# Cross statistics: four key copies into diagonal blocks against one copy and four SBUF transfers

## What was changed

The integer keys of batches 1 to 7 are copied from the turn bank once, to a tile of 128 rows (k_rows), and SyncE starts four transfers from there that write the four diagonal blocks. The scores of a batch wait for these transfers. The turns move from the places 1, 2, 3 (keys, queries, queries) to 2, 3, 5, with the shifted queries at 4 and 6 as before, and within a step they stand behind the first exponent product instead of at the end. The load of the feed-forward weights is issued behind the last batch's transfers, and the semaphores of the ended phases are cleared first.

```diff
--- before.py
+++ after.py
@@ -1368,7 +1368,7 @@
             unit_step = [u // 2 for u in range(len(units))]
             TOGETHER, LAG = 2, 6
             products = lambda g: [[(u, a) for u in (2 * g, 2 * g + 1) for a in range(2)]]
-            shift_tiles, shift_places, turn_places = [(0, 1, 2), (3, 4)], [4, 6], [1, 2, 3]
+            shift_tiles, shift_places, turn_places = [(0, 1, 2), (3, 4)], [4, 6], [2, 3, 5]
         U, GROUPS = len(units), len(units) // TOGETHER
         units_at = {}
         for i in range(B):
@@ -1416,6 +1416,9 @@
         first_filled = P.event("first_filled", 0).sem
         first_read = {kind: P.event(f"first_{kind}_read", 0).sem for kind in "kq"}
         turn_filled, turn_read = P.event("turn_filled", 0).sem, P.event("turn_read", 0).sem
+        BLOCKS_FILLED = 16 * PER_TILE
+        blocks_filled, keys_copied = P.event("blocks_filled", 0).sem, P.event("keys_copied", 0).sem
+        k_rows = None if own_kv else P.sb("k_rows", [128, QT, M], BF16)
         scores_ready, max_ready = P.event("scores_ready", SPAN).sem, P.event("max_ready", SPAN).sem
         split, shifts_ready = P.event("split", 0).sem, P.event("shifts_ready", 0).sem
         turned_scores, exp_ready = P.event("turned_scores", U).sem, P.event("exp_ready", U).sem
@@ -1434,9 +1437,17 @@
         with nc.Block() as block:
             @block.sync
             def _(sp):
+                P.clear_ended(sp)
                 if not own_kv:
+                    for i in range(1, B):
+                        sp.wait_ge(keys_copied, i)
+                        if i >= 4:
+                            sp.wait_ge(turned_scores, (i - 2) * U)
+                        for c in range(PER_TILE):
+                            r = c * SLOT
+                            sp.dma_start(blocks(i)[r:r + SLOT, :, c, :], k_rows[r:r + SLOT, :, :]) \
+                                .then_inc(blocks_filled, 16)
                     G.weights.load_first(sp)
-                P.clear_ended(sp)
 
             @block.gpsimd
             def _(g):
@@ -1565,6 +1576,8 @@
                         if i == 0:
                             chunks = k_chunks if kind == "k" else q_chunks
                             pe.wait_ge(first_read[kind], next(c for c, (_, js) in enumerate(chunks) if tile in js) + 1)
+                        elif kind == "k" and not own_kv:
+                            pe.wait_ge(blocks_filled, BLOCKS_FILLED * i)
                         else:
                             pe.wait_ge(turn_read, number_of(i, kind, tile) + 1)
                     if n >= 2:
@@ -1647,6 +1660,9 @@
                         last.then_inc(scores_ready, 1)
                     if now:
                         last_unit.then_inc(turned_scores, 1)
+                    if not own_kv:
+                        for i, kind, js in turns.get(n, []):
+                            turn_chunk(i, kind, js)
                     for i, g, part in sums_at.get(n, []):
                         if part:
                             sums(i, g, part)
@@ -1658,8 +1674,9 @@
                     for i, g, part in sums_at.get(n, []):
                         if not part:
                             sums(i, g, part)
-                    for i, kind, js in turns.get(n, []):
-                        turn_chunk(i, kind, js)
+                    if own_kv:
+                        for i, kind, js in turns.get(n, []):
+                            turn_chunk(i, kind, js)
                     if own_kv and FILL_STEPS[0] <= n < FILL_STEPS[1]:
                         P.keep_warm(pe, WARM_FILL)
                     if last_turn < n <= last_step:
@@ -1690,6 +1707,8 @@
                 if kind == "k" and own_kv:
                     at = (i * QT + js[0]) * N
                     return copy(G.k_turned[:, at:at + len(js) * N], turned[:, 0:len(js) * N])
+                if kind == "k" and i:
+                    return copy(k_rows[:, :, :].rearrange("p j m -> p (j m)"), turned[:, 0:QT * M])
                 if kind == "k":
                     for c in range(PER_TILE):
                         r = c * SLOT
@@ -1754,9 +1773,13 @@
                     for i, kind, js in turns.get(n, []):
                         if kind in ("k", "q"):
                             v.wait_ge(turn_filled, number[i, kind, js] + 1)
-                            if kind == "k" and not own_kv and i >= 4:
-                                v.wait_ge(turned_scores, (i - 2) * U)
-                            copy_chunk(turn_bank, i, kind, js, nc.vector.tensor_copy).then_inc(turn_read, 1)
+                            last = copy_chunk(turn_bank, i, kind, js, nc.vector.tensor_copy)
+                            if kind == "k" and not own_kv:
+                                last.then_inc(keys_copied, 1)
+                                v.wait_ge(keys_copied, i)
+                                v.sem_inc(turn_read, 1)
+                            else:
+                                last.then_inc(turn_read, 1)
                 v.wait_ge(groups_summed, B * GROUPS)
                 nc.vector.tensor_reduce(S[:, WMAX:WMAX + 1], sum_bank, AX.X, ALU.min).then_inc(step, 1)
                 v.wait_ge(step, 1)
```

## The computation

```python
def fq_sym(x, bits=AQ_BITS):
    qmax = 2.0 ** (bits - 1) - 1.0
    delta = jnp.maximum(jnp.max(jnp.abs(x)), 1e-08) / qmax
    q = jnp.clip(jnp.round(x / delta), -qmax - 1.0, qmax) * delta
    return x + jax.lax.stop_gradient(q - x)
...
def attention(x, ctx, Wq, Wk, Wv, Wo, bo, heads):
    b, n, c = x.shape
    m = ctx.shape[1]
    dh = c // heads
    q = fq_sym(x @ Wq)
    k = fq_sym(ctx @ Wk)
    v = fq_sym(ctx @ Wv)
...
    scores = jnp.einsum('bhnd,bhmd->bhnm', q, k) * dh ** (-0.5)
    w = jax.nn.softmax(scores, axis=-1)
    w = fq_zero(w)
```

## The kernel as it stood

| what | value |
|---|---|
| time, median of 3 | 918.23 us (915.53 to 976.02) |
| time of the profiled execution | 915.52 us |
| its span on the slowest core | 913.7 us |
| spans of the 8 cores | 908.1 to 913.7 us |
| busy: TensorE, VectorE, ScalarE, GpSimd | 88%, 55%, 48%, 22% of the span |
| first scores of the cross statistics | 439.7 us from the start |
| granted TensorE clock, 458 to 530 us | 1.00 of 2.4 GHz |

### Profiler output for the unedited kernel

How to read it: one execution, slowest core, us unless ns; L and a number is a source line. 1 busy time by engine, 2 the same in 40 slices (tenths; PEclk the granted TensorE clock), 3 DMA queues, 4 the chain that set the end, 5 groups by cost and what they waited for, 6 DMA issues and landing times. The chain is left out here.

```text
span 913.7 us, 15511 instructions; the slowest of 8 cores (908.1 to 913.7 us)
## 1 busy us (share of the span) xinstructions
PE 805.2 (88%) x5634; PEld 474.7 (52%) x5634; DVE 500.7 (55%) x989; ACT 442.5 (48%) x951; POOL 197.8 (22%) x392
## 2 busy tenths in 40 slices
PE   6998999999989998998788988989888899679886
PEld 5554643333344444444445466656656566456663
DVE  5566488888353788885877633135344314341622
ACT  1221358888855677771267852106707120580450
POOL 1003355665250010010766310010010001001000
PEclk9998999999985799999999989999999998699997
DMA  7500000000000000000700003020052315000000
GB/s 184 133 1 1 0 2 2 3 1 2 2 0 1 2 1 1 1 1 1 253 1 2 1 1 114 0 92 1 1 170 83 128 26 151 11 1 1 1 1 14
DMA packets 10441, 31.80 MB, mean 35 GB/s; under 512 B 2816, under 2 KB 6432, under 8 KB 9728
## 3 DMA queue, kind: packets, MB, share of 16 engines
q1 hardware_dynamic: 9792, 29.34, 10.3%
q10 hardware_dynamic: 576, 1.48, 0.6%
HBM read 30.48 MB, written 0.33 MB: 34 GB/s over the span
## 5 line engine op out<-in xcount | busy, mean ns | idle before, releaser
L1750 DVE TENSOR_REDUCE max_all<-units 128x4 f32<-128x1024 f32 (+1 forms) x120 | 143.9, 1200 | 25.4 <-PE units L1584 13.9
L1720 ACT ACTIVATE l0s_statistics_E<-units,scalars 128x512 f32<-128x512 f32 x160 | 105.3, 690 | 20.5 <-PE units L1601 19.3
L2060 ACT ACTIVATE l0s_apply_E<-units,scalars 128x1024 f32<-128x1024 f32 x80 | 87.7, 1115 | 30.2 <-PE units L1950 29.8
L2148 DVE TENSOR_SCALAR l0s_apply_E_int<-l0s_apply_E 128x1024 bf16<-128x1024 f32 x80 | 57.7, 722 | 37.9 <-ACT l0s_apply_E L2060 36.0
L1601 PE MATMUL units<-l0s_statistics_shifted,arena 32*128 32x256 bf16 x320 | 59.5, 271 | 9.0 <-ACT l0s_statistics_E L1720 8.9
L1200 PE MATMUL units<-l0s_wqkv_sb,project_turned 128*128 128x320 f32 x192 | 59.8, 455 | 2.5 <-DVE project_turned L1032 1.4
L1720 ACT ACTIVATE l0c_statistics_E<-units,scalars 120x512 f32<-120x512 f32 x80 | 50.5, 685 | 22.5 <-PE units L1598 22.4
L1614 PE MATMUL units<-l0s_statistics_E,l0s_statistics_ones 128*32 128x256 f32 x640 | 50.9, 391 | 0.7 <-ACT l0s_statistics_E L1720 0.4
L1200 PEld LDWEIGHTS units<-l0s_wqkv_sb,project_turned 128*128 128x128 f32 x192 | 35.6, 196 | 22.2 <-issue 8.2
L538 ACT ACTIVATE arena<-units,l_bias 128x104 f32<-128x104 f32 (+2 forms) x112 | 36.6, 390 | 15.1 <-DVE l_bias L595 15.1
L169 PE MATMUL units<-ident_sb 128*128 128x128 f32 x228 | 31.8, 293 | 12.3 <-DMA ident_sb<-in_ident 4.4
(11 more groups left out here) (392 smaller groups left out, 1632.7 us busy)
## 6 DMA issues: line engine op xcount, KB each, us to landing
arena<-in_l0f_w SPq DMA_DIRECT2D x1, 3840.0 KB, 14.6
weights<-in_l1f_w SPq DMA_DIRECT2D x1, 3840.0 KB, 15.0
x_sb<-in_x SPq DMA_DIRECT2D x1, 1600.0 KB, 14.0
arena<-in_l0f_w SPq DMA_DIRECT2D x1, 1600.0 KB, 17.8
weights<-in_l1f_w SPq DMA_DIRECT2D x1, 1600.0 KB, 18.1
arena<-in_l_wo SPq DMA_DIRECT2D x1, 1600.0 KB, 8.6
l0s_wqkv_sb<-in_l0s_wqkv ACTq DMA_DIRECT2D x3, 480.0 KB, 9.1
x_sb<-in_x SPq DMA_DIRECT2D x3, 320.0 KB, 4.5
```

Source lines behind the costliest of these rows:

```text
L1720: nc.scalar.activation(E[0:key_parts, m % E_UNITS, 0:cols], exp_bank(m)[0:key_parts, 0:cols], ACT.Exp, scale=S[0:key_parts, SCORE:SCORE + ...
L1750: nc.vector.tensor_reduce(G.max_all[:, i * HALVES:(i + 1) * HALVES, AT_ONCE * p:AT_ONCE * (p + 1)] .rearrange("p t h -> p h t"), scores_of ...
L2060: nc.scalar.activation(E[0:kk, n % BUFFERS], unit(n)[0:kk, :, 0:KT * N], ACT.Exp, scale=S[0:kk, SCORE:SCORE + 1]).then_inc(exp_ready.sem, 1)
L2148: nc.vector.tensor_scalar(E_int[0:kk, n % BUFFERS].rearrange("p a n -> p (a n)"), E[0:kk, n % BUFFERS].rearrange("p a n -> p (a n)"), MAGI ...
```

## Forecast, written ahead of the run

The prediction took turns and copies, no engine, to bound the cross statistics. Saving 10 us over seven batches, less 1 to 2 us for the spread and nothing for the weights' load, gave 909 us from 918, range 903 to 917.

## Timing with the edit

New time over old: 0.994, so faster.

| | before | after |
|---|---|---|
| time, median of 5 | 918.23 us | 912.06 us |
| ratio to before, 95% interval | 1 | 0.994 [0.9921, 0.996] |
| time of the profiled execution | 915.52 us | 912.06 us |
| its span on the slowest core | 913.7 us | 910.3 us |
| spans of the 8 cores | 908.1 to 913.7 us | 901.8 to 910.3 us |

"The stage" is here the time from a core's first score product of the cross statistics to its first score product of the apply phase behind it. The kernel is 0.6% faster by the ratio, about 5.5 us. Each of the two sets of five executions holds one that a lowered clock had slowed, and the ratio leaves such executions out.

A forecast was written before the change was run, and what follows sets the result against it.

The forecast's parts named there:

- No engine bounds the stage; turns and copies do: Cross statistics: no engine fills the 10.76 us batch; keys wait for the turn bank, the query turn for four key copies.
- One copy over 128 rows costs as much as one over 32 rows: Key copies on VectorE: the new copy takes about 0.475 us like one of the four, saving VectorE 1.4 us per batch.
- A turn of its own for each step takes away the wait for the second turn: The 2.96 us step holding two turns: one turn per step removes its wait for the second turn.
- Five steps of 9.3 us in sum: One batch of cross statistics: steps of 1.70, 1.80, 1.85, 2.10 and 1.85 us, 1.46 us less per batch, 10 us over seven.
- The spread takes 3.5 to 4 us: Four key transfers in one queue: 3.5 us are free, so up to 0.5 us late; 1 to 2 us taken back.
- Moving the weights' load costs and brings nothing: Load moved from the stage's start to its last quarter: finishes about 20 us before the phase using it, no effect.
- The sum, 8 to 9 us off 918 us: Whole kernel: 10 us saved over seven batches, less 1 to 2 us for the spread; 909 us predicted.

## Looking back

### Why the prediction was right, and where it was not

The stage walks through 8 batches of 5 steps, and a period is the time of one batch.

What happened, in one line: the key copies taken off VectorE shorten a batch from 10.76 to 9.63 us where the blocks come in time, and the four transfers that replace them came 0.3 to 2.1 us too late from the third batch on, which, with a longer wait in front of the second, took back 3.8 us of the 7.8 us that the stage could have gained. The change measured 0.994 of before [0.9921, 0.996], about 5.5 us; with the keys turned two steps earlier (and the queries one and two steps) the wait is gone, the stage (from the first score product of the cross statistics to that of the apply phase) takes 93.1 us instead of 96.9 us, and the ratio is 0.9906 [0.9885, 0.9927]. With two of the four transfers left out and the turns where the change has them, the stage takes 93.2 us.

- **No engine bounds the stage; turns and copies do.** Right. (TensorE turns, that is transposes, keys and queries through one shared PSUM bank, the turn bank, and each turn waits until the one before it was copied out.) TensorE's turn of the next queries waited for four key copies of 1.90 us together, and the keys' turn for ScalarE's copy. With the four copies put back and the rest of the change kept, the period of a batch was 10.76 us again and the ratio 0.9984 [0.9963, 1.0005].
- **One copy over 128 rows costs as much as one over 32 rows.** Right: 0.46 us. VectorE lost 1.4 us of work per batch, as forecast.
- **A turn of its own for each step takes away the wait for the second turn.** Half right. By itself it took nothing from the period; it moved the wait to the next step. On top of the spread it shortens an undisturbed period from 10.16 to 9.63 us, but it turns the keys a step later, and in sum it gave nothing: with the old order and the spread the stage took 96.0 us, with both 96.9 us.
- **Five steps of 9.3 us in sum.** Too low. Four steps came out at 1.67, 1.73, 2.06 and 1.96 us beside a wait, but with the blocks in time the first is 2.01 us, since its query turn waits for ScalarE to empty the turn bank. The undisturbed period is 9.63 us, measured with two of the four transfers left out. The saving to be had was 1.13 us a batch, 7.9 us over seven, and not 10 us; the stage showed 7.8 us of it (100.9 against 93.1 us) with the keys turned early.
- **The spread takes 3.5 to 4 us, at most half a microsecond more than there is room for, 1 to 2 us in all.** This is the step that failed in size. (The spread is what SyncE's four transfers do, which write the diagonal blocks from the one copy; the room is the time from the end of that copy until the blocks are needed.) The forecast took one transfer's time from a load of before (3.1 us), added little for the other three, and took every batch to be alike. For a quiet batch, in which no issue and no landing was long, its result was right, though by other terms: one transfer lands in 2.0 us, each is issued only when the one ahead has held SyncE's queue for 0.6 us, and the blocks are there 3.9 to 4.0 us after the copy, with 3.6 us of room. These 0.3 to 0.4 us cost nothing, as the next batch's first step is shorter by as much (1.67 instead of 2.01 us). What cost was what the forecast had no term for. The step in front of the second batch took 3.6 us on every core, against 2.4 us with two transfers. In the batches behind it some issues held the queue for up to 1.8 us instead of 0.6 us, which came to 1.6 us per core in the mean. In front of the sixth batch a landing took up to 3.8 us instead of 2.0 us, another 1.1 us in the mean. On two cores the clock fell behind that stall, 1.5 us each. Over the stage it all cost 3.8 us in the mean of the cores (96.9 against 93.1 us) and 5.8 us at the worst core (99.1 against 93.3 us). Why single issues and landings are long is open. The page "DMA: Bandwidth & Descriptors" of the Trainium skill (section "Issuing engines are not separate DMA queues") calls the time on the sequencer usually small relative to the DMA itself; here it was 0.6 us against 2.0 us for one transfer, and over four of them more than the landing of the last, so the measurement decides.
- **Moving the weights' load costs and brings nothing.** Right for the place where it went: the load landed some 30 us ahead of the first product that reads it, where 20 us were forecast. But it hid a condition. Put back to the start of the stage, ahead of the key transfers in the same queue, the step in front of the second batch took 13.4 to 17.1 us instead of 3.6 us, and the time was 923.48 us, 1.0066 of before.
- **The sum, 8 to 9 us off 918 us.** The direction and the range were right, the size was a half too large. Two errors have one sign: the floor of the period by 0.33 us a batch, and the lateness of the transfers. Against them stands the part behind the stage, which came out 1.5 us shorter in the mean of the cores (371.8 against 373.2 us) though its instructions are the same. The stage itself gave only 4.1 us of the 5.5 us; the rest was no part of the forecast, and that the sum came as near as it did is in part luck. It need not be the luck of one execution: in the traces of all five experiments this part was shorter than before, 369.6 to 371.6 us in the mean. Why is open. It takes 370 to 374 us from core to core in both kernels and goes with the granted clock: in the change a core at 0.80 through one 50 us stretch needed 374.1 us, one at 0.84 in the same stretch 371.4 us. What decides which core gets which was not tried.

Two fences on this last point, from the changed kernel: one 50 us stretch of core 0 and the same of core 4 (busy us of each engine with counts, then the granted clock, DMA share and GB/s).

```profile
782.60:832.60 50.00, 40.00 (x222) 27.99 (x223) 13.99 (x40) 25.24 (x135) 3.65 (x7) 0.84 0.00 1
```

```profile
785.40:835.40 50.00, 39.99 (x205) 27.30 (x206) 13.14 (x40) 25.25 (x135) 2.92 (x5) 0.80 0.00 1
```

So a core's place in the order of the cores is set by both parts. In the profile with the keys turned early the slowest core, at 908.2 us, was one of the two that needed about 374 us behind the stage, where the other six needed 367 to 371 us; the time is that core's.

### What to carry to other kernels

When transfers take over copies of an engine, count from the end of the copy: the issue time of each transfer ahead of the last (three of 0.6 us here), plus the last one's time from issue to landing (2.0 us here), plus a tail. Without the tail that is 3.8 us, near the 3.9 to 4.0 us of the quiet batches; the slowest blocks came 5.7 us after the copy. Give the step that needs the data the larger number: the quiet batches lost nothing, and the tail, with the longer wait in front of the second batch, took back half of the stage's gain. If the room is short, turn the source earlier: it cost no instruction here and was worth more than the order that the change had chosen. Issuing from a second engine's queue was not tried. The page "DMA: Bandwidth & Descriptors" of the Trainium skill (section "Rules for kernel authors") says the same in general, to issue a DMA early and wait on it late; the 93.1 us stage against 96.9 us is its measure in this case. And look at what else is in the queue: a small transfer behind a large load came when the load was done.

### What the runs showed of the hardware

**Issues of equal transfers are not equally long.** Of the key transfers of a core the median issue took 0.59 to 0.60 us in every run, the longest between 0.75 and 2.5 us, and the longest landing between 2.3 and 4.0 us (leaving out the run with the load ahead). In the change, seven of the eight cores had their longest step from the third batch on (3.01 to 3.98 us) in the same place, in front of the sixth batch, and it was the landing that was long there: the four issues took 2.5 to 2.8 us together, and the blocks came 4.7 to 5.7 us after the copy. What they collide with is open.

**A stall can cost more than its length.** On core 3 of the changed kernel the step in front of the sixth batch took 3.98 us, and the two after it 2.77 and 2.17 us instead of 1.67 and 1.73 us. The stretches of that core (busy us of TensorE, its weight loads, VectorE, ScalarE and GpSimd, then the granted clock):

```profile
484.00:486.00 2.00, 2.00 (x28) 1.07 (x20) 1.79 (x3) 1.39 (x3) 1.99 (x3) 1.00 0.33 66
486.00:488.00 2.00, 0.14 (x4) 0.00 (x0) 0.10 (x1) 1.02 (x2) 1.53 (x6) 1.00 0.03 3
488.00:490.00 2.00, 1.80 (x12) 1.11 (x15) 0.79 (x1) 0.58 (x1) 1.91 (x2) 0.62 0.00 0
490.00:492.00 2.00, 2.00 (x13) 0.81 (x13) 0.56 (x2) 0.75 (x2) 0.12 (x1) 0.53 0.00 0
492.00:494.00 2.00, 1.94 (x20) 0.92 (x18) 1.30 (x2) 1.77 (x4) 0.00 (x0) 1.00 0.00 0
```

TensorE worked 0.14 us of the two before 488 us, and the clock then fell to its lower level of 1.2 GHz for most of four microseconds. The two steps lost 1.5 us to it, on top of the 2.1 us of the stall. Core 4, with a step of 3.88 us in the same place, went the same way: its clock was 0.50 from 488 to 490 us, and the next two steps took 2.84 and 2.09 us. Core 2, with 3.86 us there, went on with steps of 1.67 and 1.72 us at a clock of 1.00. The page "TensorE: Matmul & The Clock Gate" of the Trainium skill (section "What's actually happening") says that the gate follows how busy the array has been of late. The stretches of core 3 agree, but the busy time of one such stretch does not tell the cores apart: from 486 to 488 us TensorE worked 0.13 us on core 2, which kept its clock, and 0.71 us on core 4, which lost it.
